# One 128-token tile of the expert stages computed through all eight experts during the scatter, and unread products at the ends of stages

## The diff under test

In the expert stages the tile with the last 128 tokens is no longer scattered. TensorE multiplies it by the weights of all eight experts, after the ranks are worked out and while GpSimd scatters the other seven tiles; ScalarE does its bias and relu, and VectorE adds the eight results up with the token's choices as factors. So 14 copies are scattered instead of 16, the table has 21 slots instead of 23, and it is loaded in groups of 1, 2, 3, 4, 4, 4 and 3 slots instead of five groups of four and one of three. The turning of the choices and the second biases move behind that work, each expert's weights get a semaphore of their own, and in the slot loop ScalarE copies the next group before the next weights.

A new helper, idle_products, issues bfloat16 products of 128 x 128 by 128 x 512 whose results nobody reads. It is called after the slots of an expert stage (26) and after its last product (3), at the end of L1a (3 and 4), of L0b and L2b (3, 4, 3 and 4) and of L3b (16).

```diff
-SLOTS = (2 * NB * T + E * (P - 1)) // P
+SLOTS = (2 * (NB * T - P) + E * (P - 1)) // P
...
+def idle_products(g, pe, bank, n):
+
+    for _ in range(n):
+        pe.matmul(g.ps[:, bank, :], g.cb[:, 0:P], g.cb[:, 0:T], start=True, stop=True)
...
-    GROUP = 4
+    SENT = NT - 1
+    GROUPS = (1, 2, 3, 4, 4, 4, 3)
+    first_of = [sum(GROUPS[:k]) for k in range(len(GROUPS) + 1)]
+    group_of = [k for k in range(len(GROUPS)) for _ in range(GROUPS[k])]
...
+        sent, x_turned, x_in = (st.sem(n) for n in ("sent", "x_turned", "x_in"))
+        expert_in = [st.sem(f"expert_in{e}") for e in range(E)]
...
                 for e in range(E):
-                    sp.dma_start(wall[:, e, 0:FF], g.experts[0, :, e * FF:(e + 1) * FF]).then_inc(expert_in, 16)
-                    sp.dma_start(wall[:, e, FF:2 * FF], g.experts[1, :, e * FF:(e + 1) * FF]).then_inc(expert_in, 16)
-                sp.wait_ge(sent, 16 * 2 * NT)
+                    sp.dma_start(wall[:, e, 0:FF], g.experts[0, :, e * FF:(e + 1) * FF]).then_inc(expert_in[e], 16)
+                    sp.dma_start(wall[:, e, FF:2 * FF], g.experts[1, :, e * FF:(e + 1) * FF]).then_inc(expert_in[e], 16)
+                sp.wait_ge(sent, 16 * 2 * SENT)
                 for k in range(groups):
-                    a, z = GROUP * k * P, (GROUP * k + size(k)) * P
-                    sp.dma_start(xg[:, GROUP * k:GROUP * k + size(k), :], g.slots[a:z, :].rearrange("(t p) w -> p t w", p=P)).then_inc(group_in[k], 16)
+                    a, z = first_of[k] * P, first_of[k + 1] * P
+                    sp.dma_start(xg[:, first_of[k]:first_of[k + 1], :], g.slots[a:z, :].rearrange("(t p) w -> p t w", p=P)).then_inc(group_in[k], 16)
                 sp.wait_ge(returned, 16 * SLOTS)
                 for b in range(NB):
-                    rows = g.rows[2 * b * T:2 * (b + 1) * T, :].rearrange("(t p k) c -> p t k c", p=P, k=2)
-                    sp.dma_start(back[:, b * KT:(b + 1) * KT, :, :], rows).then_inc(back_in[b], 16)
+                    a, z = b * KT, min(SENT, (b + 1) * KT)
+                    rows = g.rows[2 * a * P:2 * z * P, :].rearrange("(t p k) c -> p t k c", p=P, k=2)
+                    sp.dma_start(back[:, a:z, :, :], rows).then_inc(back_in[b], 16)
...
+                pe.transpose(g.ps[0:E, 1, 0:P], g.w("e2_b2"), g.w("ident")).then_inc(b2_turned, 1)
+                for t in range(SENT):
+                    b, at = t // KT, t % KT * P
+                    mm = pe.transpose(g.ps[:, 6 + b, at:at + P], g.xn[:, b, at:at + P], g.w("ident"))
+                    if t % KT == KT - 1 or t == SENT - 1:
+                        mm.then_inc(tok_turned, 1)
+
+                def full_hidden_products(e):
+                    pe.wait_ge(expert_in[e], 32)
+                    if e >= 2:
+                        pe.wait_ge(full_relu, e - 1)
+                    for f in range(FT):
+                        mm = pe.matmul(g.ps[:, 2 + e % 2, f * P:(f + 1) * P], wall[:, e, f * P:(f + 1) * P], g.xn[:, 1, T - P:T], start=True, stop=True)
+                    mm.then_inc(full_hidden, 1)
+
+                def full_results(e):
+                    pe.wait_ge(full_relu, e + 1)
+                    for f in range(FT):
+                        mm = pe.matmul(g.ps[:, 4 + e // 4, e % 4 * P:(e % 4 + 1) * P], hd[:, e % 2, f, :], wall[:, e, FF + f * P:FF + (f + 1) * P],
+                                       start=(f == 0), stop=(f == FT - 1))
+                    mm.then_inc(full_out, 1)
+
+                full_hidden_products(0)
                 pe.wait_ge(mask_ready, 1)
                 flat = mask.rearrange("p t e -> p (t e)")
-                pe.matmul(g.ps[:, 2, 0:NT * E], g.cb[:, ONES:ONES + P], flat, start=True, stop=True).then_inc(counted, 1)
+                pe.matmul(g.ps[:, 0, 0:SENT * E], g.cb[:, ONES:ONES + P], flat[:, 0:SENT * E], start=True, stop=True).then_inc(counted, 1)
...
+                pe.wait_ge(b2_in, 1)
...
+                for e in range(E):
+                    if e + 1 < E:
+                        full_hidden_products(e + 1)
+                    full_results(e)
+                pe.wait_ge(slots_ready, 1)
                 for b in range(NB):
...
+                        pe.matmul(g.ps[0:E, b, at:at + P], picks_of[:, 0, t, :], g.w("ident"), start=True, stop=False)
+                        mm = pe.matmul(g.ps[0:E, b, at:at + P], picks_of[:, 1, t, :], g.w("ident"), start=False, stop=True)
...
@@ -545,19 +582,22 @@
                     pe.wait_ge(group_in[k], 16)
                     if k >= 2:
                         pe.wait_ge(x_in, k - 1)
-                    for j in range(size(k)):
-                        mm = pe.transpose(g.ps[:, 4 + k % 2, j * P:(j + 1) * P], xg[:, GROUP * k + j, 0:P], g.w("ident"))
+                    else:
+                        pe.wait_ge(full_sum, E)
+                    for j in range(GROUPS[k]):
+                        mm = pe.transpose(g.ps[:, 4 + k % 2, j * P:(j + 1) * P], xg[:, first_of[k] + j, 0:P], g.w("ident"))
...
+                idle_products(g, pe, 0, 26)
                 for b in range(NB):
                     for t in range(b * KT, (b + 1) * KT):
                         at = (t - b * KT) * P
-                        pe.wait_ge(summed, t // 2 + 1)
+                        pe.wait_ge(summed, min(t, SENT - 1) // 2 + 1)
                         mm = pe.matmul(g.ps[:, 6 + b, at:at + P], both[:, t, :], g.w("ident"), start=False, stop=(t % KT == KT - 1))
                     mm.then_inc(total, 1)
+                idle_products(g, pe, 0, 3)
 
             @block.scalar
             def _(act):
...
+                act.activation(b2_t[:, :], g.ps[0:E, 1, 0:P], ACT.Copy).then_inc(b2_in, 1)
+                act.wait_ge(cleared, 1)
+
+                def take_tokens(b):
+                    a, z = b * KT, min(SENT, (b + 1) * KT)
                     act.wait_ge(tok_turned, b + 1)
-                    act.wait_ge(cleared, 1)
                     for k in range(2):
-                        act.activation(tok[:, k, b * KT:(b + 1) * KT, 0:P], g.ps[:, 6 + b, :].rearrange("p (t c) -> p t c", c=P), ACT.Copy).then_inc(tok_in, 1)
-                act.wait_ge(b2_turned, 1)
-                act.activation(b2_t[:, :], g.ps[0:E, 3, 0:P], ACT.Copy).then_inc(b2_in, 1)
+                        act.activation(tok[:, k, a:z, 0:P], g.ps[:, 6 + b, 0:(z - a) * P].rearrange("p (t c) -> p t c", c=P), ACT.Copy).then_inc(tok_in, 1)
+
+                def full_relus(e):
...
+                    if e == 0:
+                        act.wait_ge(ids, 2)
+                    for f in range(FT):
+                        ins = act.activation(hd[:, e % 2, f, :], g.ps[:, 2 + e % 2, f * P:(f + 1) * P], ACT.Relu, bias=wall[:, e, 2 * FF + f:2 * FF + f + 1])
+                    ins.then_inc(full_relu, 1)
+
+                take_tokens(0)
+                full_relus(0)
+                take_tokens(1)
+                for e in range(1, E):
+                    full_relus(e)
                 for b in range(NB):
                     act.wait_ge(mask_turned, b + 1)
-                    act.activation(mask_t[:, b * KT:(b + 1) * KT, :], g.ps[0:E, 4 + b, :].rearrange("e (t c) -> e t c", c=P), ACT.Copy).then_inc(mask_in, 1)
+                    act.activation(mask_t[:, b * KT:(b + 1) * KT, :], g.ps[0:E, b, :].rearrange("e (t c) -> e t c", c=P), ACT.Copy).then_inc(mask_in, 1)
 
                 def x_copy(k):
                     act.wait_ge(x_turned, k + 1)
...
@@ -611,16 +671,14 @@
                     act.activation(wsel[:, n % 3, :], wall.rearrange("p e c -> p (e c)")[:, bass.ds(e * SET, SET)], ACT.Copy).then_inc(chosen, 1)
 
                 act.wait_ge(experts_ready, 1)
-                act.wait_ge(expert_in, 16 * 2 * E)
-                act.wait_ge(ids, 2)
                 choose(0)
                 choose(1)
                 x_copy(0)
                 for n in range(SLOTS):
+                    if n == first_of[group_of[n]] and group_of[n] + 1 < groups:
+                        x_copy(group_of[n] + 1)
                     if n + 2 < SLOTS:
                         choose(n + 2)
-                    if n % GROUP == 0 and n // GROUP + 1 < groups:
-                        x_copy(n // GROUP + 1)
 
             @block.vector
             def _(dve):
@@ -648,6 +706,7 @@
                                                  op0=ALU.mult, op1=ALU.add).then_inc(picks, 1)
                         k += 6
                 dve.tensor_tensor(mask[:, :, :], picks_of[:, 0, :, :], picks_of[:, 1, :, :], ALU.add).then_inc(mask_ready, 1)
+                dve.tensor_tensor(keep[:, :], picks_of[:, 0, SENT, :], picks_of[:, 1, SENT, :], ALU.add).then_inc(keep_ready, 1)
...
-                dve.tensor_scalar(spare[:, :], g.w("e2_slot"), float(2 * NB * T), None, ALU.add).then_inc(plan, 1)
+                dve.tensor_scalar(spare[:, :], g.w("e2_slot"), float(2 * SENT * P), None, ALU.add).then_inc(plan, 1)
                 dve.wait_ge(plan, 9)
...
 
+                dve.wait_ge(keep_ready, 1)
```

(87 more changed lines are left out.)

26 lines of the change are left out of this document (8 added, 18 removed).

## The computation

```python
def _L2_ffn_ref(x, gate_w, gate_b, w1, b1, w2, b2):
    ...
    probs = jax.nn.softmax(xt @ gate_w + gate_b, axis=-1)
    _, idx = jax.lax.top_k(probs, TOP_K)
    one_hot = jax.nn.one_hot(idx, NUM_EXPERTS, dtype=xt.dtype)
    mask = (one_hot.sum(axis=1) > 0).astype(xt.dtype)
    h1 = jax.nn.relu(jnp.einsum('th,ehf->etf', xt, w1) + b1[:, None, :])
    out_e = jnp.einsum('etf,efh->eth', h1, w2) + b2[:, None, :]
    out = jnp.einsum('eth,te->th', out_e, mask)
...
x = x + _L2_ffn_ref(_layernorm(x, axis=-1), L2_ffn_gate_w, ...)
```

## Where the time went without the edit

| | before |
|---|---|
| time, median of 3 runs | 2908.37 us (2906.75 to 2912.24) |
| the profiled execution: its time, its span | 2909.99 us, 2908.4 us |
| TensorE (PE) busy | 2280.9 us, 78% |
| TensorE weight loads (PEld) | 1080.1 us, 37% |
| VectorE (DVE) busy | 1790.6 us, 62% |
| ScalarE (ACT) busy | 1394.1 us, 48% |
| GpSimd (POOL) busy | 863.1 us, 30% |
| mean granted TensorE clock | 0.912 of full speed |

### Profiler output for the unedited kernel

How to read it: one execution, slowest core, us unless ns; L and a number is a source line. 1 busy time by engine, 2 the same in 40 slices (tenths; PEclk the granted TensorE clock), 3 DMA queues, 4 the chain that set the end, 5 groups by cost and what they waited for, 6 DMA issues and landing times. The chain is left out here.

```text
span 2908.4 us, 36691 instructions
## 1 busy us (share of the span) xinstructions
PE 2280.9 (78%) x12494; PEld 1080.1 (37%) x12494; DVE 1790.6 (62%) x3175; ACT 1394.1 (48%) x2320; POOL 863.1 (30%) x854
## 2 busy tenths in 40 slices
PE   6678879999866757777766788799998668576777
PEld 2231244544355236223222222445443542352232
DVE  5958475555545725985559495655556456259865
ACT  5534626555432434645455355265554325346454
POOL 2822141000235333742037211510002343327420
PEclk8997999999978878999989989899999788789999
DMA  3002000000032131000000020000000321300000
GB/s 143 0 6 77 13 1 9 1 1 1 0 104 62 56 100 34 0 1 1 11 5 0 22 62 12 1 9 1 1 1 1 105 66 52 102 33 0 1 1 15
DMA packets 58913, 80.93 MB, mean 28 GB/s; under 512 B 10784, under 2 KB 38944, under 8 KB 58464
## 3 DMA queue, kind: packets, MB, share of 16 engines
q1 hardware_dynamic: 49376, 63.81, 6.8%
q0 software_dynamic: 4992, 10.76, 1.1%
q10 hardware_dynamic: 4352, 3.94, 0.5%
HBM read 53.83 MB, written 26.08 MB: 27 GB/s over the span
## 5 line engine op out<-in xcount | busy, mean ns | idle before, releaser
L2269 ACT ACTIVATE L1b_pr<-ps,L1b_mneg 128x512 f32<-128x512 f32 x256 | 173.8, 683 | 190.9 <-DVE L1b_mneg L2310 190.9
L2308 DVE TENSOR_REDUCE L1b_m<-ps 128x2 f32<-128x1024 f32 x128 | 156.7, 1225 | 88.7 <-PE ps L2159 82.9
L96 ACT ACT_TABLE_LOAD x44 | 56.5, 1283 | 283.0 <-PEq L495 66.2
L1520 POOL TENSOR_TENSOR L0a_db<-L0a_du,L0a_bs 128x1024 f32<-128x1024 f32 x64 | 150.5, 2360 | 105.2 <-DVE L0a_du L1631 59.6
L1520 POOL TENSOR_TENSOR L3a_db<-L3a_du,L3a_bs 128x1024 f32<-128x1024 f32 x64 | 150.5, 2360 | 104.1 <-DVE L3a_du L1631 57.6
L1943 ACT ACTIVATE L0b_pt<-ps 128x1024 f32<-128x1024 f32 x128 | 125.6, 1023 | 97.8 <-PE ps L1843 97.7
L2031 DVE TENSOR_REDUCE L0b_mx<-ps 128x1 f32<-128x512 f32 x256 | 157.8, 682 | 20.9 <-PE ps L1830 18.2
L267 POOL CAST L1g_xc<-xn 128x512 bf16<-128x512 f32 x2 | 1.5, 732 | 558.9 <-DVE xn L142 558.9
L2334 DVE COPY L1b_prt<-ps 128x512 f32<-128x512 f32 x128 | 88.5, 691 | 126.5 <-PE ps L2172 126.2
L1648 DVE TENSOR_TENSOR_SCAN L3a_hs<-ps,L3a_db 128x1024 f32<-128x1024 f32 x64 | 146.0, 2281 | 5.4 <-ACT ps L1440 5.4
L1648 DVE TENSOR_TENSOR_SCAN L0a_hs<-ps,L0a_db 128x1024 f32<-128x1024 f32 x64 | 146.0, 2281 | 4.6 <-ACT ps L1440 4.6
(11 more groups left out here) (697 smaller groups left out, 5267.4 us busy)
## 6 DMA issues: line engine op xcount, KB each, us to landing
L2f_wall<-expert_dram SPq DMA_DIRECT2D x32, 256.0 KB
L2g_wall<-expert_dram SPq DMA_DIRECT2D x32, 256.0 KB
weights<-w_dram SPq DMA_DIRECT2D x5, 941.5 KB, 13.7
L0b_qs<-stack_dram SPq DMA_DIRECT2D x32, 96.0 KB, 2.2
stack_dram<-L0b_cut SPq DMA_DIRECT2D x24, 128.0 KB, 2.1
L2b_qs<-stack_dram SPq DMA_DIRECT2D x32, 96.0 KB, 2.3
stack_dram<-L2b_cut SPq DMA_DIRECT2D x24, 128.0 KB, 2.1
L2f_xg<-slots SPq DMA_DIRECT2D x10, 288.0 KB, 4.8
```

Of the source, the lines that this page charges most:

```text
L1520: pool.tensor_tensor(db[:, n % DEEP, :, :], du[:, b, :, :], bcast(bs[:, n % DEEP, :], 1, 2), ALU.mult).then_inc(input_ready, 1)
L2269: act.activation(pr[:, s % 2, h, :], g.ps[:, 2 * (s % 2) + h, :], ACT.Exp, bias=mneg[:, s % 2, h:h + 1], accum_out=total[:, u % 2, t, h:h ...
L2308: dve.tensor_reduce(m[:, s % 2, :], g.ps[:, 2 * (s % 2):2 * (s % 2) + 2, :], AX.X, ALU.max).then_inc(max_raw, 1)
```

## Measured

Change in run time: -0.24%.

| | before | after |
|---|---|---|
| median of 12 runs each | 2909.42 us (2905.77 to 2912.24) | 2902.18 us (2898.38 to 2907.78) |
| ratio, 95% interval | | 0.9976 [0.9967, 0.9984] |
| the profiled execution: its time, its span | 2909.99 us, 2908.4 us | 2902.24 us, 2900.6 us |
| mean granted TensorE clock | 0.912 | 0.930 |

The account below looks back on a forecast made before the run. Expert stages were taken as bound by a chain: GpSimd's scatter to the first group, then TensorE's slots. 10.6 us for each expert stage, 42 for four, plus about 9 from five other norms made 51 us: 2857 us, 2842 to 2876.

Parts of the forecast that it names:

- the eight experts beside the scatter: Expert stage, TensorE during the scatter: eight experts at a slot's pace take 15.3 us and fit into 19.52 us idle.
- The scatters taken off: Start of an expert stage: two scatters fewer on GpSimd's part of the chain save 2.5 us.
- the small first group: Expert stage's first slots: one tile instead of four, with products at full speed, gives about 1.5 us, counted as 1.
- The rival that the prediction named: Expert stages: TensorE at half speed through the scatter, 33 us in all, each stage 5.9 us later: 2932 us; slower, chance 0.04.
- The rival's other condition: Outside the expert stages: the unread products return nothing, part of the 2932 us case; slower had chance 0.04.
- The slots: Expert stage's slot loop: two slots fewer at 1.91 us each save 3.8 us a stage.
- The end of an expert stage: Turning at the end of an expert stage: unread products in the gap ahead give an estimated 1.5 us.
- The norms: Norms after gaps: unread products return 1.8 us behind each expert stage and about 9 us at five other slow norms.

## Review

### Why the prediction named the right direction and missed most of the size

**The main cause: the eight experts beside the scatter took 32.0 us instead of 15.3.** The prediction read from the trace that TensorE idles for 19.52 us while GpSimd scatters, and reckoned that eight experts at a slot's pace fit into that. The idle time was there; the pace was not. While the scatter runs, the semaphore increments by which TensorE reports its products done come late: in one expert stage the sixth expert's hidden units reached ScalarE 11.5 us after their recorded end, ScalarE stood idle for 8.2 to 10.2 us ahead of that expert in each of the four stages, and the seventh expert's relus began only when the last copy had been scattered. With the scatter held until the experts were done, the same products took 17.0 us and no increment was late. So each stage's first slot result came 4.0 us later on average (47.5 to 51.5 us behind the stage's start) instead of 3.5 us earlier: 30 of the 44 us between forecast and outcome. 68 unread float32 products with 128 columns put beside the scatter of the kernel before did the same damage without the tile: 2933.48 us against 2907.89 (one run each), with the first results at 50.9 to 53.6 us. 72 unread bfloat16 products with 512 columns there left it at 2908.87 (one run); their increments were late as well, by 8 us and more, but nobody waits for them, and most of the products were through before their pace fell.

**The scatters taken off.** Two fewer were to give 2.5 us. The last copy did begin 3.1 us earlier behind the stage's start in the stage looked at, but that time is not on the path any more: the first slot's turning stands behind the experts and the choices, not behind the transfer of the first group. For the same reason the small first group gained nothing, although in that stage the first slot's products did run at full speed, 1.13 us for 2.04.

**The rival that the prediction named.** It put TensorE at half speed through the whole scatter, 33 us for the experts. The experts did take 32.0 us, but by coincidence, as the reason did not come true: when the hold-up set in, the granted clock was 1.00 (2.4 GHz), TensorE was busy for 4.09 of 6.60 us and then not at all for 8 us. Nor did a stage become 5.9 us longer, but 1.3: the experts began 6 us ahead of the scatter (818.33 against 824.36 in the stage looked at), and the first result came 4.0 us later. The rival's other condition, that the unread products elsewhere return nothing, did not come true either, and so the time ended on the faster side.

**The slots.** Two fewer were to give 3.8 us a stage; they gave 1.85. A term that was mis-sized: the pace of the others rose from 1.92 to 2.02 us a slot. With groups of four, and copies and rows in their old order, the changed kernel had its 1.92 to 1.93 us again, the slots gave the 3.8 us, and it took 2890.06 us against 2910.4 for the kernel before on the same chip. These three edits were put back together, so the runs do not tell which of them costs most.

**The end of an expert stage.** An estimated 1.5 us was to come from the unread products there; the stretch became 0.9 us shorter, and with these products alone 0.2. The 16 turning products there took 3.78 us before and 2.23, 3.00, 3.21 and 3.39 us in the four stages of the change; with the unread products alone they took 3.48 to 3.68. So the full 1.5 us came in one stage of four. Between the unread products and the turning TensorE still stood empty for 2.2 to 2.3 us; that this is the reason is not shown.

**The norms.** The step held in its sum and failed in its parts. The prediction took nine slow norms from the mean of 2.48 us, four of them behind expert stages, and 16 us to win. Ten were slow, but only one of the four behind expert stages; that one had been shown and was taken for all four. The norms' products fell from 79.5 to 65.6 us, 13.9 us, and all stages but the expert ones together became 13.3 us shorter. The unread products alone made the kernel before 19 us faster (2891.03 against 2910.4 us; ratio 0.994 [0.9922, 0.9958]); the rest of the change without them made it 21 us slower (2931.22 us; 1.0077 [1.0059, 1.0095]). So the whole gain is the unread products', and the tile with its new groups takes most of it back. With groups of four again, tile and unread products together took 2890.06 us, so the tile itself then neither cost nor gained anything that shows: the slots' 3.8 us a stage went into the later start.

**What stays open.** Why TensorE's increments are late beside the scatter, and whether the number of instructions, their type or their operands decides when their pace falls. All traces here are of recorded executions; whether the recording takes part, since some increment records are missing in that same stretch, was not tried. Nor do the two halves add up by their medians: +21 and -19 us make +1, and the whole measured -7.

### What to carry to other kernels

Idle time of an engine is room for work only if the work keeps its pace beside what runs there: price it by a row in which both run together, not by a row from a quiet stretch. Look at the semaphore increments too, and not only at the recorded products: beside GpSimd's scatter TensorE's recorded products ran on at full pace for a while here, wide and narrow ones, when their increments were already late, and a chain in which every step waits for the one before was slowed from there on. And measure the halves of a change apart: one half gained 19 us, and the other cost 21.

### What the runs showed of the hardware

- Beside an indirect scatter by GpSimd (one copy of 128 rows every 1.26 us), unread float32 products with 128 columns fell from 60 records in 7.10 us to 17 in 11.00 us and came back to 62 in 8.50 us when it was over. Unread bfloat16 products with 512 columns ran at their pace for 63 to 71 of 72 and then broke off too, in one stage twice, for 1.53 and 1.72 us.
- The recorded end of a product can be far ahead of its semaphore's increment: 11.5 us in the change and 12.4 us for the unread narrow products, against 14 ns in the median. Increments that were kept back came in a burst, eight within 0.41 us, each for four products that take 0.86 us. A wait whose releaser the profile calls "remote" on a kernel with one core was the sign of it (10.20 us on ScalarE).
- The gap that a stage's end leaves on TensorE was worth filling: with unread products alone added the mean of a norm product fell from 754 to 640 ns, and the mean granted clock rose from 0.912 to 0.925.
